# A transformer layer with routed experts on one Trainium2 core: the first group's scores spread over four projection chunks, and unread matmuls between the short TensorE jobs of the last chunk

## Chip, cores and metric

The kernel runs on one core of one Trainium2 chip. The metric is the device time of one launch in microseconds (us); the kernel before took 983.94 us (median of 3 runs, 983.84 to 986.07). In what follows PE is TensorE, PEld its weight loads, DVE is VectorE, ACT is ScalarE, POOL is GpSimd and SP is the engine that issues most DMAs.

## What is computed

One layer over 4 x 1024 tokens of width 256, in float32: attention with 16 heads of 16 columns, then a feed-forward in which each token goes to one of 8 experts.

```python
x = x + attn(layernorm(x), q_w, k_w, v_w, o_w)
#   q, k, v = projections; scores = q @ k.T / 4 - slope[h] * |i - j|, causal
#   out = softmax(scores) @ v; out @ o_w
x = x + ffn(layernorm(x))
#   eid = argmax(x @ centroids.T); alpha = sigmoid(<x, centroids[eid]>)
#   xln = layernorm(x) * ln_g[eid] + ln_b[eid]
#   x + alpha * (relu(xln @ w1[eid] + b1[eid]) @ w2[eid] + b2[eid])
```

## The kernel before

The tokens are cut into 8 chunks of 512 (`CH = 8`), two for each sequence. The program has four parts, and each engine has its own list of instructions, written out by hand; semaphores join them.

**Projections.** For chunk k = 0 to 7, DVE takes row statistics (L1073, L1077), POOL the reciprocal deviation (L703, L705), DVE the normalised rows (L1083), PE turns them (`turn`, 8 transposes, L1351) into PSUM banks 0 and 1, ACT copies them out (L887), and PE multiplies: four outputs of 128x512 for Q and K (L1418, banks 2 to 5, two matmuls each) and V (L1435, banks 6 and 7). Q and K are kept as three bfloat16 parts: ACT writes the first part (L895), DVE the remainder (`resid`, L1142, two buffers) and its bfloat16 copy, the second part (L1146), POOL the third (L716), SP stores all three to DRAM (L600). The first seven chunks hold nothing else.

**Scores and maxima.** A group is 4 heads of one sequence; there are 16. `load_group` (L576) brings a group's Q and K parts back by 13 DMAs. For each group 48 score blocks of 128 queries by up to 512 keys are made (12 steps of 4 heads, L1406, one matmul each), and DVE takes the maximum of each row: on the diagonal by an operation with a mask and a read of its accumulator (L1105), elsewhere by a reduction (L1108). For group 0 this is done ahead of the attention: 12 of its blocks stand between the projections of chunk 7, through banks 0 and 1; the other 36 follow when chunk 7 is done, through banks 0 to 3, with nothing between them. The maxima are split into parts by POOL (L733 to L741), turned by PE (L1450), copied by ACT (L918) and put by DMA beside the queries (`put_maxima`, L615).

**Attention.** For group n, PE makes transposed scores again with the maxima in them (L1459), ACT takes exp (L986), PE multiplies by V (L1478). Between these stand the 48 score blocks of group n + 1, whose PSUM banks come from a ring of three (7, 4, 5). From the fifth group on, finished chunks go through the output projection and the routing in the same stream. DVE starts the maxima of group 1 only when all Q and K parts are stored (L1159).

**The last chunk and the experts.** After group 15 the last two chunks are finished one short job at a time: transposes (L1351), output projection (L1519), affinities (L1539), rank matmuls (L1554 to L1558), list matmuls (`fill_list`, L1570 and L1571), tile numbers (L1593, L1594) and token ids (L1603), each waiting for ACT, DVE or POOL. POOL then gathers the tokens by DMA, and 39 tiles of 128 tokens go through their expert (L1711, L1721).

## Time and profile before

| | |
|---|---|
| median of the runs | 983.94 us |
| the profiled execution | 983.94 us, its span 981.8 us, 2.14 us outside the span |
| PE busy | 915.3 us, 93% of the span |
| DVE, ACT, POOL busy | 646.4, 516.4, 446.1 us |
| mean granted PE clock | 0.968 of full |
| start of chunk 0, chunk 4, chunk 7 on PE | 12.42, 58.73, 92.32 us |
| start of group 0's attention on PE | 123.81 us |
| first tile's tokens turned | 686.16 us |

A granted clock of 1.00 is 2.4 GHz and one of 0.50 is 1.2 GHz. Busy time of PE is modelled, so a stretch that reads as fully busy at half clock, or with 128x512 matmuls that wait for banks, isn't one in which PE is at its peak. The profile's line numbers are those of the kernel before.

### The profile page before, as it was taken

Reading aid. Unit: us, or ns where it says so; the run is one execution under the profiler, and the core shown is the slowest. Engines: PE = TensorE matmul, PEld = TensorE weight load, DVE = VectorE, ACT = ScalarE, POOL = GpSimd, SP = SyncE. Lnnn points to the kernel's source line nnn. Section 1 sums busy time; section 2 is a strip of 40 time slices with the busy share of each in tenths; the row PEclk is TensorE's granted clock in tenths of the full one; section 3 lists DMA queues with packets and bytes.
Section 4 is the critical chain, followed back from the end, with each engine's and each line's share of the span. In section 5 each row is a group of like instructions: output and inputs, shape, how many; then the busy total and the mean of one; then the engine's idle time right before and its main releaser. Section 6 shows DMA issues by size and latency. Waiting matters only on the chain.

```text
span 981.8 us, 19306 instructions
## 1 busy us (share of the span) xinstructions
PE 915.3 (93%) x6105; PEld 553.3 (56%) x6106; DVE 646.4 (66%) x2086; ACT 516.4 (53%) x869; POOL 446.1 (45%) x755
## 2 busy tenths in 40 slices
PE   5999899999999999999999999973999999999996
PEld 3665333333343444433444434353999999999995
DVE  5667988888888788888888887155334434444342
ACT  2444166676756666667567566824344344443440
POOL 4544223322248676666585776861122232232321
PEclk9999789999999999999999999985999999999998
DMA  7783654225650753456428505754812111111100
GB/s 231 178 257 139 130 67 57 44 35 67 89 65 21 114 67 57 76 68 89 79 32 132 67 19 134 286 144 109 295 47 64 39 44 57 47 56 34 44 25 0
DMA packets 68011, 88.53 MB, mean 90 GB/s; under 512 B 9899, under 2 KB 52254, under 8 KB 67746
## 3 DMA queue, kind: packets, MB, share of 16 engines
q1 hardware_dynamic: 62948, 75.04, 37.2%
q0 software_dynamic: 4992, 12.61, 4.3%
q8 instruction: 36, 0.59, 0.3%
q14 instruction: 35, 0.29, 0.1%
HBM read 63.88 MB, written 26.10 MB: 92 GB/s over the span
## 4 chain that ended last, share of the span: by engine, by line
PE 82%; DVE 12%; issue 2%; ACT 1%; DMA 1%; POOL 1%; POOLq 0%; DVEq 0%; ACTq 0%
PE ps L1711 14%; PE ps L1721 14%; PE ps L1478 13%; PE ps L1406 13%; PE ps L1459 10%; PE ps L1418 6%; DVE ps L1105 5%; PE ps L1351 5%; PE ps L1519 3%; PE ps L1435 3%; DVE mx L1108 3%; DVE st L1173 1%; DVE arena L1167 1%; DVE mx L1105 1%; ACT arena L986 1%
## 5 line engine op out<-in xcount | busy, mean ns | idle before, releaser
L986 ACT ACTIVATE arena<-ps 128x1024 f32<-128x1024 f32 (+3 forms) x384 | 295.9, 813 | 127.1 <-PE ps L1459 125.2
L1105 DVE CUSTOM_DVE_ANT_0 ps<-ps,maskF 128x512 f32<-128x512 f32 (+3 forms) x512 | 240.3, 514 | 40.4 <-PE ps L1406 36.6
L1406 PE MATMUL ps<-arena 99*128 99x512 bf16 (+3 forms) x768 | 233.6, 338 | 19.7 <-DVE mx L1105 11.3
L1406 PEld LDWEIGHTS ps<-arena 99*128 99x128 bf16 x768 | 73.5, 97 | 211.8 <-DVE mx L1105 87.7
L1459 PE MATMUL ps<-arena 102*128 102x512 bf16 (+3 forms) x768 | 190.3, 329 | 1.0 <-DVE mx L1105 0.7
L1108 DVE TENSOR_REDUCE mx<-ps 128x1 f32<-128x512 f32 x256 | 164.4, 685 | 27.9 <-PE ps L1406 26.0
L1478 PE MATMUL ps<-arena 128*32 128x512 f32 (+3 forms) x1536 | 163.7, 498 | 0.0
L795 POOL TENSOR_SCALAR_AFFINE_SELECT arena<-arena 128x512 f32<-128x512 f32 x128 | 81.3, 635 | 152.4 <-ACT arena L986 151.4
L1711 PEld LDWEIGHTS ps<-arena 128*128 128x128 f32 x1248 | 146.9, 194 | 3.5 <-issue 1.6
L1711 PE MATMUL ps<-arena 128*128 128x128 f32 x1248 | 147.2, 277 | 1.2 <-DVE arena L1313 1.2
L1721 PE MATMUL ps<-arena 128*128 x624 | 141.3, 380 | 0.0
L1042 ACT ACTIVATE arena<-ps,tabT 128x128 f32<-128x128 f32 x156 | 44.5, 368 | 161.5 <-PE ps L1711 161.5
L858 POOL DMA_INDIRECT arena<-packed_tokens,ids x39 | 40.2, 1031 | 195.2 <-DVE arena L1341 184.2
L1721 PEld LDWEIGHTS ps<-arena 128*128 128x128 f32 x624 | 115.5, 190 | 14.2 <-issue 0.2
L1321 DVE TENSOR_SCALAR arena<-ps,tabT 128x128 f32<-128x128 f32 x156 | 43.9, 344 | 106.7 <-PE ps L1711 106.7
L1459 PEld LDWEIGHTS ps<-arena 102*128 102x128 bf16 x768 | 69.0, 98 | 37.4 <-ACT arena L986 6.9
L1351 PE MATMUL ps<-identF,arena 128*128 128x128 f32 x398 | 62.9, 281 | 20.0 <-DVE arena L1083 9.7
L1050 ACT COPY arena<-arena 128x2048 f32 x39 | 74.0, 1899 | 10.9 <-SPq L673 9.0
L1105 DVE DVE_READ_ACCUMULATOR2_ANT mx<- 128x1 f32 x512 | 71.8, 140 | 0.0
L1351 PEld LDWEIGHTS ps<-identF,arena 128*128 128x128 f32 x398 | 48.9, 144 | 29.3 <-issue 20.4
L1478 PEld LDWEIGHTS ps<-arena 128*32 128x32 f32 x1536 | 30.3, 108 | 57.4 <-issue 40.6
L1418 PE MATMUL ps<-arena 128*128 128x512 f32 x128 | 58.8, 605 | 0.8 <-ACT arena L887 0.8
(154 smaller groups left out, 871.6 us busy)
## 6 DMA issues: line engine op xcount, KB each, us to landing
arena<-qk_parts SPq DMA_DIRECT2D x192, 128.0 KB
arena<-in_L_ffn_w_dram SPq DMA_DIRECT2D x16, 1024.0 KB, 10.9
qk_parts<-arena SPq DMA_DIRECT2D x32, 384.0 KB, 2.6
packed_tokens<-arena SPq DMA_DIRECT2D x8, 1026.0 KB, 7.9
arena<-in_L_attn_x_dram SPq DMA_DIRECT2D x16, 512.0 KB, 5.2
arena<-mrows SPq DMA_DIRECT2D x96, 4.0 KB, 1.8
b2r<-in_L_ffn_b_dram SPq DMA_DIRECT2D x1, 1024.0 KB
arena<-packed_tokens,ids POOLq DMA_INDIRECT x39, 3.4
```

Source lines behind the costliest of these rows:

```text
L795: pool.affine_select(out=block_cols, in_=block_cols, pattern=[[0, HG], [1, P]], compare_op=ALU.is_ge, fill=0.0, base=0, channel_multiplier ...
L986: act.activation(probs[s % 3][:, 2 * p:2 * p + 2, c:], ps[:, 2 * p:2 * p + 2, c:], ACT.Exp).then_inc(exp_s, 1)
L1050: act.copy(first[:, u], w_cols[:, bass.ds(e * EACH, DC * F)]).then_inc(first_s, 1)
L1105: dve.tensor_tensor_reduce(src, src, maskF[:, HALF - w:], 1.0, LOW, ALU.add, ALU.max, dst).then_inc(max_s, 1)
L1108: dve.tensor_reduce(dst, src, AX, ALU.max).then_inc(max_s, 1)
L1351: return pe.transpose(dst, src, identF[0:rows, 0:rows])
L1406: pe.matmul(ps[:, score_bank(n, s, h), 0:chunk_cols(s)], q_aug[u][0:KS, t // 4, h, (t % 4) * P:(t % 4 + 1) * P], k_aug[u][0:KS, h, c * HAL ...
L1418: mm = pe.matmul(ps[:, 2 + i, :], wqkv[:, i // 2, c, m:m + P], xnT[:, f, c], start=(c == 0), stop=(c == DC - 1))
L1459: mm = pe.matmul(ps[:, h, c:], k_aug[u][0:KE, h, kt * P:(kt + 1) * P], q_aug[u][0:KE, half, h, c:], start=True, stop=not (s in DIAG and st ...
L1478: mm = pe.matmul(ps[32 * h:32 * h + 32, 6, c:], v_grp[u][:, kt, h, :], probs[s % 3][:, h, c:], start=(kt == 0), stop=(s in (3, NS - 1)))
L1711: mm = pe.matmul(ps[:, 1 + b // 4, b % 4 * P:(b % 4 + 1) * P], first[:, u, c * F + b * P:c * F + (b + 1) * P], eT[:, u, c], start=(c == 0) ...
L1721: mm = pe.matmul(ps[:, 5 + u, 0:D], hT[:, b], w_cols[:, bass.ds(e * EACH + (DC * F + b * D), D)], start=(b == 0), stop=(b == FC - 1))
```

## The change

It has three parts.

1. Group 0's 48 score blocks are dealt out over chunks 4 to 7, 12 to each (`EARLY`, `EACH_CHUNK`): eight between the Q and K matmuls, four between those for V. Blocks 0 to 7 of a chunk use banks 0 and 1, blocks 8 to 11 banks 2 and 3. DVE's maxima of these blocks stand between its pieces of the projections; its row statistics and normalisation are cut into pieces of one of four rows and moved one chunk earlier. The run of 36 blocks behind chunk 7 is gone. The loops over chunks are written out. Group 1's load (13 DMAs) goes from behind chunk 7 to behind chunk 5.
2. The bfloat16 copy of the second part moves from DVE to ACT, in all eight chunks. PE's `turn` for the next chunk moves from ahead of both V jobs to between them, and ACT's copy of it likewise.
3. Matmuls that nothing reads (`run_on`: 128 columns of weights, 512 columns, bfloat16, into bank 6) are put between PE's jobs behind group 15: 58 of them at twelve places, the last 14 ahead of the first tile.

```diff
+EARLY = 4
+EACH_CHUNK = 48 // (CH - EARLY)
@@ score_bank
-        return h % 2 if s < 3 else h
+        i = (4 * s + h) % EACH_CHUNK
+        return i % 2 + (2 if i >= 8 else 0)
@@ SP
+                    if k == CH - 2 and i == 1:
+                        put_maxima(0, 0, 0)
+                if k == CH - 3:
+                    load_group(1, 1)
-            load_group(1, 1)
@@ ACT
+                first_part(0)
...
+                first_part(1)
+                second_part(0)
+                first_part(2)
+                second_part(1)
...
+                first_part(3)
+                second_part(2)
+                second_part(3)
+                copy_v(0)
+                if k < CH - 1:
+                    copy_xt(k + 2, 1 - f)
+                copy_v(1)
@@ DVE
+                if k < EARLY:
+                    row_sums(k + 1)
+                    normalise(k + 1)
+                    for i in range(4):
+                        residual_part(k, i)
+                    if k == EARLY - 1:
+                        row_sums(k + 2)
+                    return
...
+                for i in range(4):
+                    maxima(2 * i)
+                    maxima(2 * i + 1)
+                    residual_part(k, i)
+                    if k < CH - 1:
+                        normalise(k + 1, (i,))
+                for i in range(4):
+                    maxima(8 + i)
+                    if k < CH - 2:
+                        row_sums(k + 2, (i,))
@@ PE
+                    if at in (8, 9):
+                        pe.wait_ge(resid_s, 4 * k + at - 7)
+                    elif at >= 2:
+                        pe.wait_ge(max_s, first + at - 1)
...
+            def run_on(count):
+
+                for _ in range(count):
+                    pe.matmul(ps[:, 6, :], identB[:, :], onesB[:, :].unsqueeze(1).broadcast_to([P, 4, P]),
+                              start=True, stop=True)
...
             turn_output(NG - 1, 1)
+            run_on(5)
             turn_attention(CH - 1, 0)
             turn_attention(CH - 1, 1)
+            run_on(2)
...
             turn_affinity(CH - 2)
+            run_on(6)
             turn_y(CH - 1, 0)
             turn_y(CH - 1, 1)
+            run_on(2)
             affinity(CH - 1)
             turn_affinity(CH - 1)
+            run_on(3)
             rank(CH - 2)
+            run_on(3)
             fill_list(CH - 3)
+            run_on(3)
             rank(CH - 1)
             count_rows()
+            run_on(6)
             fill_list(CH - 2)
+            run_on(3)
             last_tiles()
             number_tiles()
+            run_on(8)
             fill_list(CH - 1)
+            run_on(3)
             choose_ids()
...
+            run_on(14)
             turn_tokens(0, 0, 1)
```

PE's instructions around the V matmuls of chunk 6 and the first projections of chunk 7, before:

```order
L1418 MATMUL ps<-arena 128x512
L1351 MATMUL ps<-identF,arena 128x128 [waits xn_s]
L1351 MATMUL ps<-identF,arena 128x128 x7
L1435 MATMUL ps<-arena 128x256 [waits v_sb]
L1435 MATMUL ps<-arena 128x256 x3
L1435 MATMUL ps<-arena 128x256 [waits v_sb]
L1435 MATMUL ps<-arena 128x256 x3
L1418 MATMUL ps<-arena 128x512 [waits resid_s,xt_sb]
L1406 MATMUL ps<-arena 128x512 [waits aug_in0,const_in]
```

And now, from the last projection of chunk 4 to the first of chunk 5 (L1691 is the projection, L1437 a score block, L1678 V, L1384 a transpose):

```order
L1691 MATMUL ps<-arena 128x512
L1437 MATMUL ps<-arena 128x256 [waits max_s]
L1678 MATMUL ps<-arena 128x256 [waits v_sb]
L1678 MATMUL ps<-arena 128x256
L1437 MATMUL ps<-arena 128x384 [waits resid_s]
L1678 MATMUL ps<-arena 128x256 x2
L1437 MATMUL ps<-arena 128x384 [waits resid_s]
L1384 MATMUL ps<-identF,arena 128x128 [waits xn_s,max_s]
L1384 MATMUL ps<-identF,arena 128x128 x7
L1678 MATMUL ps<-arena 128x256 [waits v_sb]
L1678 MATMUL ps<-arena 128x256
```

The transposes now stand between the two V jobs and wait for DVE's maxima too, and the score blocks stand in between.

ACT's instructions of one of the first chunks, before (L895 first part, L887 copy of the turned rows, L905 V):

```order
L895 ACTIVATE arena<-ps 128x512 [waits qk_ready] x4
L887 COPY arena<-ps 128x512 [waits xt_ready] x2
L905 COPY arena<-ps 128x4x64 [waits v_ready]
L905 COPY arena<-ps 128x4x64
L905 COPY arena<-ps 128x4x64 [waits v_ready]
L905 COPY arena<-ps 128x4x64
```

And now (L975 first part, L980 second part, L986 V, L890 the turned rows):

```order
L975 ACTIVATE arena<-ps 128x512 [waits qk_ready] x2
L980 CAST arena<-arena 128x512 [waits resid_s]
L975 ACTIVATE arena<-ps 128x512 [waits qk_ready]
L980 CAST arena<-arena 128x512 [waits resid_s]
L975 ACTIVATE arena<-ps 128x512 [waits qk_ready]
L980 CAST arena<-arena 128x512 [waits resid_s] x2
L986 COPY arena<-ps 128x4x64 [waits v_ready]
L986 COPY arena<-ps 128x4x64
L890 COPY arena<-ps 128x512 [waits xt_ready] x2
L986 COPY arena<-ps 128x4x64 [waits v_ready]
L986 COPY arena<-ps 128x4x64
```

The copy of the turned rows now stands behind two second parts and the first V copy.

PE's instructions now at the end of the last chunk's lists (L1560 the list matmuls, L1715 `run_on`, L1574 `last_tiles`, L1582 and L1583 `number_tiles`):

```order
L1560 MATMUL ps<-row_hot,col_hot 128x128
L1715 MATMUL ps<-onesB,identB 128x512 x3
L1574 MATMUL ps<-tiles_colB,beforeB 8x1 [waits afft_sb,tiles_s]
L1582 MATMUL ps<-past,list_tiles 128x39 [waits aff_sb,past_s]
L1583 MATMUL ps<-past,ones_rows 128x39
L1715 MATMUL ps<-onesB,identB 128x512 x8
L1559 MATMUL ps<-row_hot,col_hot 128x128 [waits rank_sb,hot_s]
```

The rows of L1715 are new; the others stand in the order they had.

## Rows read from the trace of the kernel before

**Rows 1.** The page, section 2: granted PE clock in 40 slices of 24.5 us.

```profile
PEclk9999789999999999999999999985999999999998
```

**Rows 2.** By stretch: length, busy PE, PEld, DVE, ACT, POOL, granted clock, DMA share, GB/s.

```profile
58.74:69.93 11.19, 11.19 (x42) 6.91 (x40) 9.25 (x23) 4.65 (x10) 5.27 (x6) 1.00 0.62 210
92.30:104.00 11.70, 11.70 (x42) 6.36 (x41) 9.57 (x29) 3.68 (x8) 4.63 (x4) 1.00 0.37 131
114.00:123.80 9.80, 8.03 (x16) 1.56 (x15) 9.77 (x27) 0.00 (x0) 0.00 (x0) 0.50 0.38 43
123.80:132.70 8.90, 8.89 (x35) 3.56 (x35) 6.45 (x24) 5.12 (x7) 2.75 (x8) 0.57 0.15 32
```

**Rows 3.** The chain of waits, 90 to 135 us: start, us, what.

```profile
92.48 0.86 PE ps L1418 x2
93.34 0.22 PE ps L1406
...
104.64 0.16 PE ps L1406
...
115.62 7.12 DVE mx L1108 x12
...
123.81 0.61 PE ps L1459
```

**Rows 4.** Timeline of DVE: start, us, line, idle before it.

```profile
78.88 0.88 DVE L1146 CAST arena<-arena 128x512 bf16<-128x512 f32 x1
...
82.96 1.38 DVE L1083 TENSOR_SCALAR arena<-arena,mv,rstd 128x256 f32<-128x256 f32 x4 [1.47 <-POOL rstd L705]
...
96.97 0.73 DVE L1105 CUSTOM_DVE_ANT_0 ps<-ps,maskF 128x512 f32<-128x512 f32 x1
97.61 0.68 DVE L1142 SCALAR_TENSOR_TENSOR arena<-ps,arena 128x512 f32<-128x512 f32 x1
98.33 0.43 DVE L1146 CAST arena<-arena 128x512 bf16<-128x512 f32 x1
```

**Rows 5.** Groups of ACT and POOL in chunks 0 to 6: count, busy, mean ns.

```profile
L887 ACT COPY arena<-ps 128x512 f32<-128x512 f32 x14 | 7.5, 593 | 0.0
...
L716 POOL TENSOR_TENSOR arena<-arena 128x512 bf16<-128x512 f32 x28 | 32.4, 1157 | 30.7 <-DVE arena L1146 30.7
```

**Rows 6.** Timeline of DVE: the statistics of chunk 5, and what they waited for.

```profile
58.80 1.41 DVE L1073 BATCH_NORM_STATS2 st<-arena 128x6 f32<-128x256 f32 x4 [2.41 <-DMA arena<-in_L_attn_x_dram]
```

**Rows 7.** The page, section 6: stores of the parts, KB each, us to landing.

```profile
qk_parts<-arena SPq DMA_DIRECT2D x32, 384.0 KB, 2.6
```

**Rows 8.** PE by single microseconds: busy time, instructions, granted clock, DMA.

```profile
110.00:111.00 1.00, 1.00 (x3) 0.96 1.18 145
...
131.00:132.00 1.00, 1.00 (x8) 0.80 0.58 186
...
646.00:647.00 1.00, 0.10 (x1) 1.00 1.05 359
...
657.00:658.00 1.00, 0.00 (x0) 0.53 0.08 28
```

**Rows 9.** Timeline of PE behind group 15, and the second tile.

```profile
652.93 1.04 PE L1351 MATMUL ps<-identF,arena 128*128 128x128 f32 x8
...
658.80 1.97 PE L1351 MATMUL ps<-identF,arena 128*128 128x128 f32 x8 [2.75 <-DVE arena L483]
...
672.09 0.29 PE L1570 MATMUL ps<-row_hot,col_hot 128*128 128x128 bf16 x1 [5.37 <-DVE row_hot L542]
...
673.66 0.31 PE L1571 MATMUL ps<-row_hot,col_hot 128*128 128x128 bf16 x1
...
696.85 3.73 PE L1711 MATMUL ps<-arena 128*128 128x128 f32 x32
```

**Rows 10.** The chain of waits from the ids to the first tile.

```profile
679.98 1.06 PE ps L1603 x4
...
688.01 5.33 PE ps L1711 x32
```

More of the change, by code:

```diff
@@ L1148, in _, with residual_part @@
[L1148 to L1152 removed]
+            def residual_part(k, i):
+                f, at = k % 2, 4 * k + i
+                dve.wait_ge(part1_s, at + 1)
+                after(dve, part3_s, at - 1)
+                dve.scalar_tensor_tensor(out=resid[:, i % 2], in0=ps[:, 2 + i, :],
+                                         scalar=HD ** -0.5 if i < 2 else 1.0, in1=parts[:, f, i, 0:HALF],
+                                         op0=ALU.mult, op1=ALU.subtract).then_inc(resid_s, 1)
```

256 lines of the change are left out of this document (131 added, 125 removed).

## The prediction, made before the changed kernel ran

> **What bounds the kernel now.** I read the clock and busy rows of the page first, then busy time by stretch over the first 133 us, then the chain of waits there, then the timelines of DVE, ACT and PE, and last the end of the attention by single microseconds. PE is the bound nearly everywhere, and its granted clock falls in two places only, 98 to 147 us and 638 to 687 us [rows 1]. Both are touched by the change.
>
> At the start three regimes follow each other [rows 2]. A plain chunk takes 11.19 us, all of it PE at full clock, with DVE at 9.25. Chunk 7, with 12 score blocks in it, is still PE without a gap, DVE at 9.57 in 11.70. Then come 36 blocks with nothing between them: there DVE is busy 9.77 of 9.80 us, PE waits for banks, and the clock stands at half. The chain says the same: projections and blocks in turn up to 104.80, then DVE (twelve reductions in a row for 7.12) up to 123.81 [rows 3]. So about 19 us go to DVE work with PE nearly unused, while beside each of chunks 4 to 6 DVE has some time left. The reader is to see that the same block costs PE 0.22 us for 512 columns when it stands between projections (93.34), but 0.59 us when DVE sets the pace (7.12 / 12).
>
> The idle share also costs clock: it fell at the end of the microsecond from 110, when PE had been waiting between short blocks, and came back within that from 131 [rows 8], so the first 7.6 us of attention, from 123.81, ran at half clock (0.57 in the mean from 123.8 to 132.7 [rows 2]).
>
> **The front, part by part.** In the new order the 48 blocks are paid by PE's rate. Plain chunk 11.19; blocks by columns at 0.22 per 512 [rows 3]:
> - chunk 4: four each of 512, 256, 384 columns, 4 x (0.22 + 0.11 + 0.165) = 1.98, so 13.2;
> - chunk 5: four each of 128, 384, 256, 4 x 0.33 = 1.3, so 12.5;
> - chunk 6: twelve of 512, 2.64, and one small transpose, so 13.9;
> - chunk 7: the old one took 104.80 - 92.48 = 12.32 [rows 3] with 1.98 of blocks in it; the new one has 512, 512, 128, again 1.98, and the transpose of the tables, which stood behind it: 12.45.
>
> Together 52.05. Chunk 4 starts at 58.74 as before (chunks 0 to 3 stay bound by PE, below), so attention starts at 110.8 in place of 123.81. I add 0.4 for stalls: 111.2, a gain of 12.6. That figure is near the floor of PE; the risk lies on one side.
>
> Does DVE keep up? A pair of 512-column blocks now costs it 0.64 + 0.64 (start to start from 96.97), 0.72 for the remainder (97.61 to 98.33) and one row of normalisation, 1.38 / 4 = 0.345 [rows 4]: 2.35 against PE's 2 x 1.08 = 2.16 (0.86 + 0.22 [rows 3]). The normalisation stands where the cast stood, at about the same price, and in chunk 7 DVE fell short by as little without holding PE. The lag is 0.2 per pair, 0.8 by the fourth pair of chunk 6, and the two banks allow about 0.75 of it. Over a chunk: 9.57 in chunk 7 [rows 2] had 12 maxima, 4 remainders and 4 casts; with 4 rows of normalisation for the casts and the statistics, 1.41 [rows 6] plus four short aggregates that I take at 0.4, it is 11.4, under 13.2. Chunk 6: 4 x 0.64 + 8 x 0.59 + 4 x 0.72 + 1.38 = 11.5, under 13.9. DVE is covered.
>
> ACT takes over 32 casts. The trace has no such operation on ACT; DVE's 0.43 [rows 4] is the lower end and ACT's own 512-column copy, 0.593 [rows 5], the near one, which I take; 0.88, the slow form on DVE, is the upper end. The work is 4 x 0.6 + 4 x 0.6 + 1.2 + 1.3 for V = 7.3 of 11.2 in a plain chunk. Its order matters more: the copy of the turned rows, for which PE's next chunk waits, is now behind the casts. From the end of the fourth projection: first part to 0.75, remainder on DVE to 1.6, cast to 2.2, V copy to 2.85, turned rows to 4.0; PE needs them after two V jobs and the turn, at 4.3. So 0.3 to 0.4 of slack, more where blocks stand in between. POOL (1.157 for each third part [rows 5], 4.6 a chunk) needs part 2, and with only two remainder buffers the remainder of i + 1 waits for the third part of i - 1: about 0.1 late in plain chunks, behind PE's own wait of one full chunk, so free.
>
> DMAs: the rows of chunk 5 landed only at 58.80 [rows 6], since they queued behind group 0's load; their statistics now stand at the end of chunk 3 and hold DVE until 60.6. The first block of chunk 4 is done at about 59.9 and the third one needs its maximum at 61.7; DVE gives it at 61.3. Just free. The same row shows that group 0's load, issued earlier on the same queue, is in by then. Group 1's 13 DMAs move ahead of chunk 6's stores; ACT next waits for stores of chunk 5, which are ahead of them.
>
> **Attention's start.** PE now arrives with the clock up. DVE may start group 1's maxima when the last parts have landed: the last third part is done about 0.8 before attention starts, the store takes 2.6 [rows 7], so 2.2 behind the start; then steps 0 to 2 of maxima take 6.2, to 8.4. Before, the clock was half for 7.6 us and PE left step 2 at 132.7, 8.9 behind the start, with DVE's last maximum of it at about 9.8. I take 1.4 gained; the bounds are 0 (the stores hold everything) and 3.8 (half of 7.6).
>
> **Behind group 15.** Clock lost at 657 [rows 8] after PE had sat 2.75 us for DVE, and half until the first tile. What full clock would give on the chain: transposes 1.97 to 1.04 and the affinities about 0.45 more, 1.37; the last list's 16 matmuls, 1.57 + 0.11 from first to last start to last end in their half-clock form (672.09 to 673.66), 0.83; the ids, 1.06 to about 0.55, 0.5; the first tile 5.33 against the 3.73 of the second [rows 9, 10], 1.6, and 0.25 for its transposes: 4.6 in all. The price: each unread matmul is 0.22 at full and 0.43 at half clock. Most stand in waits that hold them: 6 x 0.22 = 1.3 in the 2.75. But PE's wait for DVE's one-hot rows is 5.37 [rows 9] and gets 6 x 0.22 = 1.3, so I expect the clock to fall there. Then the list runs at half clock, three unread matmuls add 1.3 ahead of `last_tiles`, for which DVE waits with nothing to hide it, and that eats the 1.37. The eight that follow bring the clock back, about as the list is due (up to 1.6 late if not, I take 0.4). From the ids (679.98 + 1.06 [rows 10]) to the first tile's tokens at 686.16 there are 5 us, and 14 matmuls fill 3.0 of them at full clock, so I keep half of the last 1.85. Sum: 1.37 - 1.3 + 0.83 + 0.5 - 0.4 + 0.9 = 1.9. The ends: 4.6, and -2.5 (half clock throughout: 1.3 + 1.6 + 0.7 + 0.8 = 4.4 of overshoot, and only the 1.85 of the first tile gained).
>
> The Trainium skill, "TensorE: Matmul & The Clock Gate", Part 4: PE-mode transpose, says that transposes don't count as PE being busy for the clock. In the microsecond from 646 PE was busy for 0.10 and the work next to it is transposes, yet the clock stayed at 1.00 [rows 8]; so the row doesn't bear the page out. By the page the unread matmuls would be worth all of 4.6, by the row what I took.
>
> **Sum.** The profiled execution equals the median, 983.94 (span 981.8 and 2.14 outside). 983.94 - 12.6 - 1.4 - 1.9 = 968.0, which I predict; with each bound in turn, 964 to 974.
>
> **Rivals.**
> - *DVE becomes the bound in the woven chunks* (15%). For: 2.35 against 2.16 per pair, and every block waits for the maximum two before it. Against: chunk 7 as it was. If the lag is not absorbed and every pair takes DVE's time plus a handshake of 0.15, 16 pairs cost 0.34 each: +5.4, 973.4. The slow cast of rows 4 (0.88 beside a POOL subtraction) shows that the two engines can hold each other up, and the pieces of normalisation now stand beside those subtractions: 12 x 0.45 = 5.4, the same time by another way. The Trainium skill's "SBUF — State Buffer" states this as a lock on a shared port pair, and names casts and tensor_scalar. By that rule the time would be the same 973.4.
> - *The unread matmuls give nothing or cost* (20%): 968 + 2 to + 4, 970 to 972.
> - *The clock stays up behind group 15 almost everywhere* (12%): the rest of the 4.6, another 2.7: 965.3.
> - *Slower* (3%): ACT is late with the turned rows at each chunk's end. Place: the copy behind two casts and V; PE's next chunk waits for it. It decides when ACT is more than 0.35 late, and to be slower on the whole it must cost (12.6 + 1.4 + 1.9 + 3) / 7 = 2.7 us at each of seven ends: 987. Casts at 0.88 would bring only 1.1 more, less 0.35: 0.8 x 7 = 5.
>
> **How the numbers follow.** Forecast 50%, 966 to 970. The range to hold 8 in 10 takes in the first two rivals and most of the third: 964 to 974. A measurement can tell 0.3%, 3 us, from no change; only the last rival and sums of two others reach there: faster 0.96, same 0.02, slower 0.02.
>
> **What would show it.** Chunks 4 to 7 at 13.2, 12.5, 13.9 and 12.5 on PE, clock 1.00 through 111, no wait of PE for maxima above 0.3, attention at 111; DVE's first maximum of group 1 some 2 us later, released by a store; behind group 15 transposes at 1.04, a fall of the clock in the wait of 5 us, the first tile part slow. The forecast is wrong if PE waits at chunk starts for ACT, if blocks start over 1.2 us apart, or if `last_tiles` stands more than 2 us behind DVE.

## The result, and the profile after

The changed kernel takes 974.28 us (median of 4 runs, 971.65 to 976.62), against 985.01 for the kernel before, run on the same chip (4 runs, 983.84 to 986.18): a ratio of 0.9891, 95% interval 0.9862 to 0.9919. It is faster, by 10.7 us where I had forecast 15.9. The forecast of 968.0 was 6.3 us too low, and its range ended at 974, just under what was measured.

The profiled execution took 975.73 us (span 974.0, 1.73 outside). Against the kernel before, whose span was 981.8, the clock row (40 slices of 24.35 us) has one low place behind group 15 where [rows 1] has two, and the one at attention's start is down to a single 8.

```profile
PEclk9999989999999999999999999997999999999998
```

The woven chunks 4 to 7, by stretch, with the columns of [rows 2]:

```profile
59.91:74.91 15.00, 13.68 (x53) 7.28 (x52) 12.84 (x41) 6.79 (x14) 5.91 (x6) 1.00 0.70 243
74.91:88.70 13.79, 13.15 (x54) 7.29 (x54) 11.89 (x41) 6.79 (x14) 5.90 (x6) 1.00 0.45 153
88.70:103.42 14.72, 14.41 (x55) 7.87 (x54) 12.78 (x30) 6.90 (x16) 6.99 (x11) 1.00 1.08 172
103.42:116.05 12.63, 12.63 (x47) 6.99 (x47) 9.31 (x19) 5.85 (x13) 4.58 (x4) 1.00 0.39 138
```

They take 15.00, 13.79, 14.72 and 12.63 us, 56.14 together, where I had 13.2, 12.5, 13.9 and 12.45. Only in the last is PE busy without a gap. Attention starts at 116.05 instead of 123.81 [rows 3]. The timeline of PE names the gaps: at 63.90 PE waits for a maximum, and at 71.95, 85.84 and 100.36 its transposes wait for the rows that DVE normalises (the number in brackets is the idle time ahead, and what ended it).

```profile
63.90 0.39 PE L1437 MATMUL ps<-arena 99*128 99x512 bf16 x1 [0.82 <-DVE mx L1121]
...
71.95 1.06 PE L1384 MATMUL ps<-identF,arena 128*128 128x128 f32 x8 [0.50 <-DVE arena L1106]
...
85.84 1.06 PE L1384 MATMUL ps<-identF,arena 128*128 128x128 f32 x8 [0.55 <-DVE arena L1106]
...
100.36 1.06 PE L1384 MATMUL ps<-identF,arena 128*128 128x128 f32 x8 [0.31 <-DVE arena L1106]
```

Behind the first gap stands a DMA. The timeline of DVE has the statistics of chunk 5 at 61.38, where [rows 6] had 58.80:

```profile
61.38 1.41 DVE L1092 BATCH_NORM_STATS2 st<-arena 128x6 f32<-128x256 f32 x4 [4.19 <-DMA arena<-in_L_attn_x_dram]
```

Behind the others stands the length of one row of normalisation. DVE's groups from 60 to 105 us give its mean (busy us, mean ns), and the timeline shows one of the twelve beside POOL's subtraction of the third part:

```profile
L1106 DVE TENSOR_SCALAR arena<-arena,mv,rstd 128x256 f32<-128x256 f32 x12 | 8.1, 679 | 0.0
```

```profile
80.08 1.15 POOL L712 TENSOR_TENSOR arena<-arena 128x512 bf16<-128x512 f32 x1 [2.21 <-ACT arena L980]
80.14 1.25 DVE L1106 TENSOR_SCALAR arena<-arena,mv,rstd 128x256 f32<-128x256 f32 x1
```

The row starts 0.06 us behind the subtraction and ends at 81.39, 0.16 behind its end at 81.23. Another comes later into its subtraction:

```profile
82.08 1.16 POOL L712 TENSOR_TENSOR arena<-arena 128x512 bf16<-128x512 f32 x1 [0.84 <-ACT arena L980]
...
82.89 0.49 DVE L1106 TENSOR_SCALAR arena<-arena,mv,rstd 128x256 f32<-128x256 f32 x1
```

It ends at 83.38, 0.14 behind the subtraction's end. Eight of the twelve rows are longer than 0.41: they start 0.06 to 0.81 behind a subtraction and take 1.25 to 0.49, and whatever the start, they end 0.14 to 0.16 behind its end. If a row only ran at a lower rate beside POOL, one that started early would have less left to do when POOL is done, and would end sooner behind it than one that started late. So a held row stands until POOL is done.

At attention's start DVE's first maximum of group 1 waits for the last store of the parts and PE waits for DVE, and a microsecond later the clock falls. These are DVE's timeline, PE's timeline, and the busy time by single microseconds (length, PE, PEld, DVE, ACT, POOL, granted clock, DMA):

```profile
118.22 0.70 DVE L1121 CUSTOM_DVE_ANT_0 ps<-ps,maskF 128x512 f32<-128x512 f32 x1 [1.33 <-DMA qk_parts<-arena]
```

```profile
119.04 0.39 PE L1437 MATMUL ps<-arena 99*128 99x512 bf16 x1 [1.25 <-DVE mx L1121]
119.78 0.22 PE L1447 MATMUL ps<-identB,mparts 128*48 128x128 bf16 x1 [0.35 <-DVE mx L1121]
```

```profile
118.00:119.00 1.00, 0.00 (x0) 0.00 (x0) 0.78 (x3) 0.68 (x1) 0.93 (x3) 1.00 0.00 0
...
120.00:121.00 1.00, 0.79 (x5) 0.26 (x6) 1.00 (x5) 0.66 (x2) 0.00 (x0) 0.63 0.00 0
121.00:122.00 1.00, 1.00 (x4) 0.56 (x5) 0.80 (x4) 0.41 (x1) 0.00 (x0) 0.50 0.02 4
...
127.00:128.00 1.00, 0.94 (x13) 0.39 (x11) 1.00 (x8) 0.72 (x2) 0.19 (x1) 0.95 1.08 109
```

Behind group 15 the clock stayed up longer and then fell in the wait for the one-hot rows, 4.00 where [rows 9] has 5.37. Counted from the turn of group 15's first maxima, which lets the same work be compared, it fell at 54.0 us where before it fell at 41.8. This is PE's timeline:

```profile
652.57 1.09 PE L1384 MATMUL ps<-identF,arena 128*128 128x128 f32 x8 [1.46 <-DVE arena L482]
...
664.61 0.29 PE L1559 MATMUL ps<-row_hot,col_hot 128*128 128x128 bf16 x1 [4.00 <-DVE row_hot L541]
...
666.29 1.49 PE L1715 MATMUL ps<-onesB,identB 128*128 128x512 bf16 x3
667.71 0.16 PE L1574 MATMUL ps<-tiles_colB,beforeB 8*8 8x1 bf16 x1
...
669.38 3.59 PE L1715 MATMUL ps<-onesB,identB 128*128 128x512 bf16 x8
672.76 0.31 PE L1559 MATMUL ps<-row_hot,col_hot 128*128 128x128 bf16 x1
...
681.86 3.81 PE L1777 MATMUL ps<-arena 128*128 128x128 f32 x32 [1.18 <-DVE arena L1346]
```

The three unread matmuls ahead of L1574 cost 1.42 at half clock, and DVE stood 1.09 for their sake; the eight ahead of the last list took 3.4 from start to start, and DVE's addition of that list waited 1.62. What came back is the first tile, 3.81 for 5.33 [rows 10]. Counted from the same turn, the token ids start at 65.6 where before they started at 64.7: up to the ids, the filled waits brought nothing on balance.

### The profile page after: what moved, and what is told of

The parts are those of the page before. It is cut to its first block, busy times and chain, and to the rows that moved or that the text cites. A ratio compares the mean times of both kernels' runs of the same rounds, so it can differ in the third digit from the quotient of the medians.

```text
span 974.0 us, 19295 instructions
## 1 busy us (share of the span) xinstructions
PE 918.8 (94%) x6163; PEld 552.9 (57%) x6164; DVE 633.6 (65%) x2054; ACT 532.8 (55%) x901; POOL 445.8 (46%) x755
## 4 chain that ended last, share of the span: by engine, by line
PE 79%; DVE 13%; DMA 2%; issue 2%; ACT 2%; POOL 1%; POOLq 0%; DVEq 0%; ACTq 0%
PE ps L1777 14%; PE ps L1787 14%; PE ps L1477 13%; PE ps L1437 13%; PE ps L1458 10%; DVE ps L1121 6%; PE ps L1384 4%; PE ps L1691 4%; PE ps L1508 3%; DVE mx L1124 2%; DMA arena<-in_L_attn_x_dram 2%; PE ps L1678 1%; DVE arena L1106 1%; DVE st L1206 1%; DVE arena L1200 1%
## 5 line engine op out<-in xcount | busy, mean ns | idle before, releaser
L1437 PE MATMUL ps<-arena 99*128 99x512 bf16 (+3 forms) x768 | 230.3, 332 | 19.4 <-DVE mx L1121 12.1
L1437 PEld LDWEIGHTS ps<-arena 99*128 99x128 bf16 x768 | 73.4, 96 | 209.6 <-DVE mx L1121 86.9
L1384 PE MATMUL ps<-identF,arena 128*128 128x128 f32 x398 | 61.9, 277 | 15.7 <-DVE arena L1106 10.9
L1691 PE MATMUL ps<-arena 128*128 128x512 f32 x128 | 63.6, 619 | 0.8 <-ACT arena L890 0.8
L1384 PEld LDWEIGHTS ps<-identF,arena 128*128 128x128 f32 x398 | 47.8, 142 | 24.0 <-issue 11.3
## 6 DMA issues: line engine op xcount, KB each, us to landing
arena<-in_L_ffn_w_dram SPq DMA_DIRECT2D x16, 1024.0 KB, 11.4
```

The costliest lines, as they stand in the source:

```text
L1384: return pe.transpose(dst, src, identF[0:rows, 0:rows])
L1437: pe.matmul(ps[:, score_bank(n, s, h), 0:chunk_cols(s)], q_aug[u][0:KS, t // 4, h, (t % 4) * P:(t % 4 + 1) * P], k_aug[u][0:KS, h, c * HAL ...
L1691: mm = pe.matmul(ps[:, 2 + i, :], wqkv[:, i // 2, c, m:m + P], xnT[:, f, c], start=(c == 0), stop=(c == DC - 1))
```

## The experiments

To compare profiles I cut each into stretches with the same work: from the first score block of group 0 to attention's first matmul; from there to the turn of group 1's first maxima in step 6 of group 0; and from the turn of group 15's first maxima to the end of the span. What lies between the last two took 473.6 to 474.0 us wherever both marks were read. The medians of the kernel before on the chips of these comparisons are 984.64 to 985.72, so a difference in us from the changed kernel's 974.28, which comes from another comparison, can be off by about 1; the ratios are each to the kernel before beside it. Profiled execution of each, in us:

| kernel | first block | to attention | to group 1's turn | last stretch |
|---|---|---|---|---|
| before | - | - | 17.86 | 366.5 |
| changed | 60.76 | 55.29 | 19.24 | 365.0 |
| e1 no unread | 60.32 | 55.80 | 16.91 | 368.8 |
| e2 before, unread | - | - | 18.37 | 365.8 |
| e3 one column | 61.00 | 52.58 | 15.87 | 366.8 |
| e4 other form | 60.68 | 56.79 | 18.26 | 364.1 |
| e5 rows early | 60.79 | 54.29 | 18.26 | 365.7 |
| e6 parts' wait late | 60.03 | 55.26 | 15.74 | 364.0 |
| e7 pieces between | 60.02 | 54.21 | 19.25 | 365.1 |
| e8 warm start | 57.33 | 55.55 | 18.24 | 364.0 |
| e9 tail counts | 60.09 | 55.42 | 16.90 | 365.0 |
| e10 cast on DVE | 59.56 | 57.66 | 17.74 | 364.9 |
| e11 all, e9's tail | 57.30 | 52.11 | 15.73 | 365.1 |
| e12 rows and pieces | 61.04 | 52.10 | 19.25 | 364.8 |
| e13 tail filled | 60.84 | 55.28 | 19.24 | 362.2 |
| e14 all | 57.28 | 52.10 | 15.74 | 362.2 |
| e15 before, warm | - | - | 18.50 | 366.8 |

### The unread matmuls: all out (e1), and alone on the kernel before (e2)

```diff
-                for _ in range(count):
+                for _ in range(0):
```

> The changed kernel without any of its 58 unread matmuls; the rest as it is. My theory: behind group 15 they gained 1.56 us net in the profile (second expert tile 7.51 earlier against 5.95 to 6.24 at the end of group 15), so this run takes 974.3 + 1.6 = 975.9, first expert tile at 5.3 again. Rival A, they are worth the whole 4.6 us of half clock: 979. Rival B, their overshoot in front of the table of tiles and the last list costs what they bring: 974 or below.

Measured: 976.61 us (974.48 to 977.21), ratio to before 0.9908, interval 0.9895 to 0.9921. 2.3 us above the changed kernel.

e2 puts `run_on` and its calls, word for word, into the kernel before.

> The kernel before with the 58 unread matmuls alone, at the same places. My theory: parts of the change add up, so it gains the same 1.6 us behind group 15 and nothing elsewhere: 985.0 - 1.6 = 983.4. Rival: the gain is bigger when DVE and PE meet at other moments (the clock stays up in the wait for the one-hot rows): 980.5. Other rival: no gain, 985.

Measured: 983.21 us (980.92 to 984.61, 9 runs), ratio 0.9977 (0.9966 to 0.9987), against a median of before of 985.60: 2.4 less. In the last stretch the three profiles without them (before, e1, e15) have 366.5 to 368.8, median 366.8; the ten with the counts as the change has them (e2 to e8, e10, e12 and the changed kernel) 364.0 to 366.8, median 364.9. The difference of the medians is 1.9, and both experiments fit 1.6 better than 4.6 or nothing.

### Whether POOL's subtraction stretches the rows (e3, e4, e7), and the cast (e10)

e3 cuts the subtraction to one column:

```diff
-                    pool.tensor_tensor(parts[:, f, i, 2 * HALF:], resid[:, i % 2], parts[:, f, i, HALF:2 * HALF],
+                    pool.tensor_tensor(parts[:, f, i, 2 * HALF:2 * HALF + 1], resid[:, i % 2, 0:1], parts[:, f, i, HALF:HALF + 1],
```

> The changed kernel with the subtraction of the third part on POOL cut from 512 columns to 1 (the rest of the third part is left at zero, so this leaves out part of the split; one memset on DVE is added ahead of the first rows). My theory: POOL's subtraction stretches the pieces of normalisation on DVE; without it they fall from a mean of 0.68 us to about 0.41, PE's waits of 0.50, 0.55 and 0.31 before its transposed rows in chunks 4 to 6 go, chunks 5 and 6 take 13.2 and 14.3, and the time is 974.3 - 1.4 = 972.9. The wait for the rows of chunk 5 at about 61 us stays. Rival: DVE is behind by its volume of work, not by contention: the pieces stay at 0.68, the waits stay, 974.

Measured: 971.36 us (969.85 to 971.68), ratio 0.9855 (0.9840 to 0.9869). DVE's groups from 60 to 105 us, against 679 ns above:

```profile
L1106 DVE TENSOR_SCALAR arena<-arena,mv,rstd 128x256 f32<-128x256 f32 x12 | 4.8, 403 | 0.0
```

The waits of 0.50, 0.55 and 0.31 are gone and the first block reaches attention in 52.58 in place of 55.29. DVE's volume of work is the same, so the rival falls. The gain was twice what I expected, and part of it is at attention's start (15.87): with short subtractions the last parts leave POOL earlier.

e4 writes the row in another form:

```diff
-                    ins = dve.tensor_scalar(xn[:, f, t], x_in[:, f, t], mv[:, f, t, 0:1], rstd[:, f, t:t + 1],
-                                            ALU.subtract, ALU.mult)
+                    ins = dve.scalar_tensor_tensor(out=xn[:, f, t], in0=x_in[:, f, t], scalar=mv[:, f, t, 0:1],
+                                                   in1=rstd[:, f, t:t + 1].broadcast_to([P, D]),
+                                                   op0=ALU.subtract, op1=ALU.mult)
```

> The changed kernel with the normalisation written as scalar_tensor_tensor with the reciprocal deviation as a broadcast operand in place of tensor_scalar with two scalars; same values. My theory: the remainder, of this form with 512 columns, takes 0.72 whether POOL subtracts or not, so a row of 256 takes about 0.45 and is not stretched: chunks 4 to 6 lose the same waits as with the short subtraction, plain chunks are PE's anyway, 974.3 - 1.2 = 973.1. Rival: this form is stretched as well or is 0.6 by itself, then nothing is gained: 974 to 975.

Measured: 975.37 us (975.18 to 975.54), ratio 0.9901 (0.9887 to 0.9915). My theory on the form fell. The timeline of this kernel shows the row at 0.48 by itself and at 1.38 beside a subtraction:

```profile
79.09 0.48 DVE L1106 SCALAR_TENSOR_TENSOR arena<-arena,mv,rstd 128x256 f32<-128x256 f32 x1
80.97 1.16 POOL L712 TENSOR_TENSOR arena<-arena 128x512 bf16<-128x512 f32 x1 [2.21 <-ACT arena L980]
81.03 1.38 DVE L1106 SCALAR_TENSOR_TENSOR arena<-arena,mv,rstd 128x256 f32<-128x256 f32 x1
```

The remainder, of the same form, is not held (0.68 or 0.69 each, also where a subtraction runs beside it), and its difference is that one of its two tensors comes from PSUM. The Trainium skill says so in "SBUF — State Buffer", Who interferes with whom: VectorE and GpSimd share one pair of ports as a lock, and a VectorE instruction with two inputs in SBUF meets a GpSimd instruction that reads SBUF, besides the copies, casts and tensor_scalar. Both halves of that rule agree with the rows here. I had used the half on tensor_scalar in the prediction and had not looked at the other before this run.

e7 keeps the form and moves the row:

```diff
                 for i in range(4):
                     maxima(2 * i)
-                    maxima(2 * i + 1)
-                    residual_part(k, i)
                     if k < CH - 1:
                         normalise(k + 1, (i,))
+                    maxima(2 * i + 1)
+                    residual_part(k, i)
```

> The changed kernel with each row of normalisation put between the two maxima of its projection instead of behind the remainder; DVE has the same instructions. My theory: there it starts before POOL's subtraction of the part before (in the trace the subtraction runs about 1.2 to 2.4 us behind the end of a projection, the row would stand at 0.1 to 0.5), so it takes 0.41 and not 0.68, as with the subtraction of one column: mean below 0.5, chunks 4 to 6 shorter by 1.4 in all, 974.3 - 2 = 972.3. Rival: DVE's order drifts against POOL's and the pieces meet the subtraction there as well: mean 0.6 or more, no gain, 974.

Measured: 973.70 us (970.58 to 977.84, 6 runs), ratio 0.9887 (0.9868 to 0.9907). The times alone can't tell it from the changed kernel; the profile can. The mean of the row falls to 427 ns, the three waits are gone, and the blocks reach attention 1.1 earlier (54.21). It is not the whole 2.7 of e3, since in chunk 4, where DVE catches up after the late rows, PE now waits 0.97 and 0.66 for maxima.

```profile
L1106 DVE TENSOR_SCALAR arena<-arena,mv,rstd 128x256 f32<-128x256 f32 x12 | 5.1, 427 | 2.9 <-POOL rstd L706 2.9
```

e10 gives the cast back to VectorE, behind its remainder:

```diff
 (ScalarE's second_part)
-                    act.wait_ge(resid_s, 4 * k + i + 1)
-                    act.copy(parts[:, f, i, HALF:2 * HALF], resid[:, i % 2]).then_inc(part2_s, 1)
+                    pass
 (VectorE's residual_part)
+                dve.wait_ge(resid_s, at + 1)
+                dve.tensor_copy(parts[:, f, i, HALF:2 * HALF], resid[:, i % 2]).then_inc(part2_s, 1)
```

> The changed kernel with the cast of the second part back on VectorE, behind its remainder, as before the change; the blocks stay dealt out. My theory: DVE then has 0.43 to 0.88 more per projection (the cast is of the kind that POOL's subtraction holds up), some 2.8 in place of 2.35 per pair, and becomes the bound in chunks 4 to 7: 16 x 0.4 = 6 us more, 980. Rival: DVE has room in the second half of each chunk, PE waits only a little more: 976.

Measured: 975.56 us (973.69 to 978.32, 6 runs), ratio 0.9906 (0.9890 to 0.9922): 1.3 above the changed kernel, where the rival had 2 and my theory 6. The blocks take 57.66 to attention, 2.4 more. What I had overlooked is where the row then stands. POOL's subtraction waits for the cast, so with the cast on DVE the row runs ahead of it or holds POOL (at 79.14 a subtraction takes 1.25 for 1.15), and its mean is 407 ns. The cast isn't held here either, 427 ns; in the kernel before, where it stood beside the subtraction of the part before, it took 635 in the same stretch. So of the 0.43 that the cast's move takes off DVE per projection, 0.27 (679 less 407) came back as a held row.

### The rows of chunk 5 (e5), and with the pieces (e12)

```diff
-                if b < B - 1:
+                k = 2 * b + f
+                if b < B - 1 and k != 3:
                     sp.wait_ge(xn_s, 2 * b + f + 1)
                     load_x(b + 1, f)
-                k = 2 * b + f
                 if k == 2:
                     for g in range(2):
                         sp.wait_ge(parts_out[g], 64)
+                    sp.wait_ge(xn_s, 4)
+                    load_x(2, 1)
                     load_group(0, 0)
```

> The changed kernel with the load of chunk 5's rows issued ahead of the 13 loads of group 0 (some 50 to 40 us, behind a wait for the normalisation of chunk 3, which is done by then) instead of one chunk later. My theory: DVE's statistics of chunk 5 at the end of chunk 3 no longer wait until 61.4, PE's wait of 0.8 to 1.5 us for the maximum at 64 goes, and all of the time in front of attention moves by 0.8 to 1.3: 973.3. Rival: group 0's load then lands later and PE's first score block waits for it instead, from 60.9 on: no gain, 974.3 or more.

Measured: 974.47 us (973.80 to 977.51), ratio 0.9900 (0.9887 to 0.9914). In the profile the statistics start at 57.14, the wait at 64 is gone, and so is 1.0 us up to attention (54.29). The first block started at 60.79 as before, so group 0's load is not late. In the times nothing of it is seen; alone it is lost in their spread, and I count it as shown by the profile only.

> The changed kernel with the rows of chunk 5 loaded ahead of group 0 and the rows of normalisation between the maxima, nothing else. My theory: these two are the whole excess of the woven chunks: first block to attention 55.3 to 52.3 us, no wait of PE above 0.3 in them; attention's start loses its 1.25 and part of the clock as before; 974.3 - 3 = 971.3. Rival: one of the waits was cover for the other and something else (VectorE's volume, ScalarE's copies) takes 1 to 2 us of it back: 54, 973.

Measured: 969.69 us (968.04 to 972.76), ratio 0.9834 (0.9821 to 0.9848). 52.10 from the first block to attention, and no wait of PE in it that its timeline shows. The two edits gave 1.0 and 1.1 alone and give 3.2 together, so each had covered a part of the other. What is left in the woven chunks is 0.5 over the forecast (worked out below).

### Attention's start (e6)

```diff
             dve.tensor_copy(centP[:, :, 0:E], centT).then_inc(cent_s, 1)
-            for f in range(2):
-                dve.wait_ge(parts_out[f], 64 * B)
...
                             if s == at and out[0] >= 0 and h == 2:
+                                if out == (0, 0):
+                                    for f in range(2):
+                                        dve.wait_ge(parts_out[f], 64 * B)
                                 sum_reciprocals(*out)
```

> The changed kernel with DVE's wait for the last stores of the parts moved from ahead of group 1's maxima to ahead of the reciprocals of group 0's first half. My theory: the maxima start with the first blocks of group 1 instead of 2.2 us behind attention's start, PE's waits of 1.25 and 0.35 go and the clock does not fall at 120: 1.6 plus some 6.5 us at half clock, which cost 1 to 3 (before, 7.6 us of it): 974.3 - 2.6 = 971.7. Rival A: only the waits go and the clock falls anyway, since DVE sets the pace of the first steps: 973. Rival B: DVE's maxima of group 1 are the bound of group 0 in any case and start-up is caught up later: 974.

Measured: 971.04 us (970.27 to 971.53), ratio 0.9861 (0.9846 to 0.9875), 3.2 below the changed kernel where I had 2.6. PE's wait of 1.25 is gone, and the clock is 1.00 in every microsecond from 117 to 131. Group 1's turn comes 15.74 behind attention's start. e1 and e9 tell the two causes apart: there the wait is as in the changed kernel, but in their profiled executions the clock did not fall between attention's start and that turn, and both took 16.9. So the wait costs 1.2 and the fall of the clock, where it comes, up to 2.3 more (19.24). Three other profiles with that wait (e4, e5, e8) have the clock at half for some 3 us in place of 7, and 18.2 to 18.3.

### The start (e8, and e15 on the kernel before)

```diff
+            pool.memset(onesB[:, :], 1.0).then_inc(warm, 1)
             pool.memset(neg_half[:, :], -0.5)
...
+            pe.wait_ge(warm, 1)
+            for _ in range(24):
+                pe.matmul(ps[:, 6, :], onesB[:, :], onesB[:, :].unsqueeze(1).broadcast_to([P, 4, P]),
+                          start=True, stop=True)
             pe.wait_ge(ident_in, 16)
```

> The changed kernel with 24 more unread matmuls ahead of the first transposes, from 1.5 us on, while PE waits for the first normalised rows until 9.6 us. My theory: chunk 0 runs at full rate from its first matmul on (16 matmuls of the projections took 9.89 us from 12.26, 8.6 to 9.0 in other profiles, of which 5.6 us at a spacing of 0.85 instead of 0.49), and the transposes ahead of it halve as well: 3 to 3.8 us less, 971, and the times of single runs lie closer together. Rival A: chunk 0 is slow because its weights and rows share the start's DMA traffic, or the granted clock of 1.00 is right: no change, 974.3. Rival B: the unread ones overrun 9.6 us and delay the first transposes: gain of 2 or less.

Measured: 970.58 us (970.55 to 971.59), ratio 0.9859 (0.9845 to 0.9873): 3.7 less. PE's timeline of chunk 0's projections, of the changed kernel and of this one:

```profile
12.26 9.89 PE L1691 MATMUL ps<-arena 128*128 128x512 f32 x16 [0.77 <-ACT arena L890]
```

```profile
1.07 7.55 PE L1390 MATMUL ps<-onesB 128*128 128x512 bf16 x24 [1.07 <-POOL onesB L689]
9.73 1.07 PE L1385 MATMUL ps<-identF,arena 128*128 128x128 f32 x8 [1.12 <-DVE arena L1107]
11.62 7.10 PE L1696 MATMUL ps<-arena 128*128 128x512 f32 x16 [0.82 <-ACT arena L891]
```

The same 16 matmuls take 7.10, as in chunk 1 (7.03), and the transposes ahead of them 1.07 for 1.94. That is full against half rate, though the granted clock reads 1.00 for both.

> The kernel before with the 24 unread matmuls ahead of the first transposes alone. My theory: the slow start is in both kernels and is no part of the change: its projections of chunk 0 fall from 8.6 to 7.1 for 16 matmuls and its transposes halve, 2.2 to 3.5 us: 985.0 - 2.8 = 982.2. Rival: the kernel before hides it, since VectorE sets the time of the 36 blocks ahead of attention and these end when they end: 984.5 or more.

Measured: 980.95 us (980.32 to 985.20, 6 runs), ratio 0.9950 (0.9937 to 0.9964), 4.8 less than before's 985.72. The rival falls: the kernel before has that cost too. The gain is more than the 2.8 that I expected, and where the rest comes from stays open, since the profile of this kernel is of an execution without the gain. Its profiled execution was its slowest (985.20) and shows the risk. There the unread matmuls were done earlier and PE waited 2.02 for the first rows, not 1.12; the clock fell at 10.6, and chunk 0 ran at half rate after all:

```profile
1.06 6.69 PE L1357 MATMUL ps<-onesB 128*128 128x512 bf16 x24 [1.06 <-POOL onesB L688]
9.77 1.14 PE L1352 MATMUL ps<-identF,arena 128*128 128x128 f32 x8 [2.02 <-DVE arena L1084]
11.67 9.97 PE L1423 MATMUL ps<-arena 128*128 128x512 f32 x16 [0.77 <-ACT arena L888]
```

### Behind group 15 (e9, e13)

```diff
-            run_on(6)
+            run_on(23)
             fill_list(CH - 2)
-            run_on(3)
+            run_on(0)
             last_tiles()
+            run_on(7)
             number_tiles()
-            run_on(8)
+            run_on(10)
             fill_list(CH - 1)
-            run_on(3)
+            run_on(2)
             choose_ids()
```

> The changed kernel with other counts of unread matmuls behind the last affinities: 23 in place of 6 in the wait of 4 us for the one-hot rows, 0 in place of 3 ahead of the job that the table of tiles waits for, 7 new ones between it and the numbering of the tiles, 10 in place of 8 ahead of the last list, 2 in place of 3 ahead of the ids. My theory: the clock stays up from 640 to the first tile, DVE no longer waits 1.09 for the table nor 1.62 for the last list, and the ids come 2.5 earlier: from the last turned maxima (609.0 in the profile of the changed kernel) to the end 362.5 in place of 365.0, 971.8. Rival: the ids wait for DVE's chain whatever PE's clock is, gain 1 or less; other rival: 23 overrun the wait because the clock is half in it, and it gets slower by up to 3.

Measured: 973.18 us (970.18 to 975.06), ratio 0.9877 (0.9860 to 0.9893). The clock stayed at 1.00 from 632 to 675, the wait of 4.00 shrank to 0.33 and the ids came 2.7 earlier as counted from group 15's turn (62.9 for 65.6). Yet the last stretch is 365.0 as it was. What this profile has less than the changed kernel's (972.78 for 975.73) lies in chunk 0 and at attention's start, which the edit doesn't touch. The fall had moved: PE had little from 672.6 on, waiting for the gathered rows, and the first tile ran at half clock. By the microsecond, and PE's timeline:

```profile
673.00:674.00 1.00, 0.00 (x0) 0.00 (x0) 0.00 (x0) 0.31 (x1) 0.70 (x2) 1.00 0.72 218
...
676.00:677.00 1.00, 0.83 (x4) 0.86 (x5) 0.02 (x1) 0.00 (x0) 0.00 (x0) 0.50 0.52 185
```

```profile
676.17 6.58 PE L1778 MATMUL ps<-arena 128*128 128x128 f32 x32 [1.18 <-DVE arena L1346]
```

So e13 fills that wait too:

```diff
-            run_on(14)
+            run_on(22)
             turn_tokens(0, 0, 1)
+            run_on(5)
```

> The changed kernel with the other counts of unread matmuls behind the last affinities, and further 22 in place of 14 in the wait for the first gathered rows and 5 new ones between the first tile's transposes and its matmuls. My theory: the clock stays at full from 640 on, the first tile takes 3.8 in place of 6.6 and starts when VectorE has the tokens: from the last turned maxima to the end 362 in place of 365, 974.3 - 3.5 = 970.8. Rival: the 22 overrun the gather or the 5 the tokens and the clock's return is paid back: 973 as with the other counts alone.

Measured: 970.80 us (969.58 to 973.01), ratio 0.9847 (0.9833 to 0.9860). The last stretch is 362.2, the first tile takes 3.81, and the gathered rows are waited for 0.23 instead of 1.93:

```profile
677.54 0.44 PE L1384 MATMUL ps<-identF,arena 128*128 128x128 f32 x2 [0.23 <-DMA arena<-packed_tokens,ids]
...
679.16 3.81 PE L1778 MATMUL ps<-arena 128*128 128x128 f32 x32
```

### All together (e11, e14)

e11 has the edits of e5, e6, e7, e8 and e9 in one kernel; e14 has e13's tail in place of e9's.

> The changed kernel with the five edits together: rows of chunk 5 ahead of group 0's load, rows of normalisation between the maxima, DVE's wait for the parts late, the other counts in the tail, and 24 unread matmuls ahead of the first transposes. My theory: the causes are separate and add up: woven chunks from the first block to attention 55.3 to 52.6 (as with the subtraction of one column), attention's start 3.5 less as with the late wait, start 3.5 less, tail 2.5 less: 974.3 - 2.7 - 3.4 - 3.6 - 2.5 = 962. Rival: they cover for each other, since the wait at attention's start is for stores whose time hangs on the front, and the clock falls elsewhere: 965 to 968.

Measured: 965.69 us (964.36 to 966.16), ratio 0.9797 (0.9785 to 0.9810). The front did what was expected (52.11 and 15.73), the tail gave nothing (365.1), and its first tile took 6.71: e9's fault again. The rival named this time, 965 to 968, and of its two causes the second, the clock's fall elsewhere; the edits of the front did not cover for each other.

> All five edits (rows of chunk 5 early, pieces between the maxima, the parts' wait late, tail counts with the gather's wait filled, unread matmuls ahead of the first transposes). My theory: the same front as in the run of all together, and the first tile at full clock: 965.7 - 2.9 = 962.8, with single runs within 1 us. Rival: something behind the first tile (its weights, the later gathers) takes it back: 965.

Measured: 962.85 us (962.73 to 962.93), ratio 0.9770 (0.9756 to 0.9783). It is the fastest version, 11.4 below the changed kernel and 22.9 below before's 985.72 in the same comparison. Its clock row has no low slice:

```profile
PEclk9999999999999999999999999999999999999998
```

## Why the prediction was wrong, and where it was right

The profiled execution was 7.7 us above the forecast (975.73 against 968.0); the median of the runs 6.3. By the forecast's own steps:

| step | forecast | measured | off by |
|---|---|---|---|
| chunk 4 starts | 58.74 | 59.91 | 1.2 |
| chunks 4 to 7, with stalls | 52.45 | 56.14 | 3.7 |
| attention's start | -1.4 | +1.4 | 2.8 |
| groups | 0 | +0.1 | 0.1 |
| behind group 15 | -1.9 | -1.5 | 0.4 |
| outside the span | 2.14 | 1.73 | -0.4 |

**The main mechanism was right.** The blocks are paid at PE's rate between projections, and chunk 7, where neither late rows nor normalisation come in, took 12.63 for a forecast of 12.45. Most of that difference is a misreading: I counted the old chunk 7 from 92.48, where [rows 3] begins, though PE began it at 92.32, so it took 12.48 and not 12.32. With the two faults taken out (e12), first block to attention took 52.10. Worked from my chunks it is 52.05 less 0.85 for the projection ahead of the first block, 51.2, with 0.4 of stalls 51.6. In the changed kernel the prediction's own sign of being wrong stands in PE's timeline: blocks over 1.2 us apart, at 61.84 and 63.90, and at 80.70 and 81.97.

**The step that failed first: "The normalisation stands where the cast stood, at about the same price".** Its place was right and its price was not. The rows took 0.68 in the mean in place of 0.41, because they now meet POOL's subtraction. My rival had this mechanism, with 0.45 a piece, and I gave it 15%. That its 973.4 lies 0.9 from the median is in part luck: it priced the rows at 5.4 where they and the late rows together cost 3.2 (e12), and the rest of the miss came from chunk 0 and attention's start, which it did not have. [Rows 4] had the mechanism, in the 0.88 of the cast; what I did not ask is which instruction POOL is running at the moment at which each piece is due. The answer was in the order of work: ScalarE casts while DVE takes the next remainder, and both end at about the same time, so POOL's subtraction and DVE's row start together (80.08 and 80.14). With the cast on DVE the row follows the cast at once and meets only the first 0.2 of the subtraction (e10); with the cast on ScalarE nothing orders the two. 12 x 0.27 = 3.3 us of DVE time became 1.4 us of PE's direct waits, and with the late rows 3.2 (e12).

**The step "Just free" failed.** I took the landing at 58.80 over from [rows 6]. The rows landed at 61.38, since their load was issued 0.6 later (50.23 for 49.66) and took 11.1 us for 9.1, in a stretch where the DMA engines are all busy (share 1.09 and 1.10). A term whose margin is 0.4 us must not rest on a landing time from a saturated stretch.

**The step on attention's start gained nothing, and in the profiled execution lost 1.4.** I had seen that DVE could begin only about 2.2 us behind the start, and it did (118.22 against 116.05). What I left out is PE behind it: 1.25 and 0.35 of waiting, and then the loss of a clock that had arrived at full. The bounds went from 0 to 3.8 of gain; nothing kept the loss out. The size of the loss is of this execution: the nine profiles with the same instructions there (the changed kernel, e1, e4, e5, e7 to e9, e12, e13) have 16.9 to 19.25, the middle one 18.26, against 17.86 before, by how long the clock was at half. So the net lies between 1.0 gained and 1.4 lost. e6 shows a gain of 2.1 (17.86 to 15.74) once the wait is moved, so the 1.4 was reachable, by an edit that the change did not make.

**Behind group 15 the net was right by luck.** Three things went as told: transposes 1.09 for 1.97, the fall of the clock in the wait for the one-hot rows, and DVE 1.09 behind for the three unread matmuls. The eight ahead of the last list cost more (1.62 where I took 0.4), and the first tile gave more (1.52 where I took half of 1.6). Up to the start of the ids my terms come to 0.5 of gain, and it was a loss of 0.9 (65.6 for 64.7 from group 15's turn); from there on they come to 1.4, and it was a gain of 2.4. The two errors cancel. A reading was off too: I wrote that the clock was lost after PE had sat 2.75 us, but that wait began at 656.05 and the clock fell at 657.1, 1.0 into it. And the one microsecond at 1.00 beside transposes (646 in [rows 8]), from which I chose between 4.6 and 1.9, is no test of whether transposes keep the clock up; no run here tests them alone. The 4.6 that I gave as the upper end is what e13's counts bring against the profiles without unread matmuls: 366.8 less 362.2.

**"Chunks 0 to 3 stay bound by PE" was right but chunk 0 isn't a constant.** Its 16 matmuls took 8.56 in the profile before and 9.89 in this one, without any change to them; other profiles without unread matmuls at the start have 8.55 (e10) to 10.06. The length follows the moment at which the clock comes up. The views print 1.00 from the start, but the first entry in the trace's list of clock changes is one to full speed at 15.3 us in the kernel before and in e10 (8.56 and 8.55), at 16.3 in e6 and e7 (9.02), at 17.9 in the changed kernel (9.89) and at 18.3 in e12 (10.06). So 1.2 us of the miss is no effect of the change.

The rival of ScalarE's lateness did not happen: its cast takes 0.61, and no gap of PE in the chunks was ended by it but the first of all, 0.77 ahead of chunk 0, which the kernel before has too. Whether the waits for ScalarE would appear with DVE's faults removed is answered by e12, where none did.

Still open: why the time of a single run of the changed kernel spreads over 5 us. Three places can differ by 1.5 to 2.8 us each from profile to profile (chunk 0, attention's start, the last stretch), and with all three filled the runs lie within 0.2 us (e14). That fits, and so does the mean granted clock of the changed kernel's four runs: 0.988 in the two long ones (975.73 and 976.62), 0.993 and 0.994 in the two short ones (972.83 and 971.65). But where the clock fell was seen in profiles of different kernels and not in two profiles of one.

## What to carry to other kernels

When a piece of work moves to another engine, check what it had been keeping apart: list, for each DVE piece with its data in SBUF, what POOL runs at that moment, and put the piece where POOL waits. Where PE waits again and again ahead of dense matmuls, fill the waits with matmuls that nothing reads up to and with the last one: the counts of e9, which left the last open, moved the fall of the clock to it and brought the last stretch nothing beyond what the change's own give, and e13, which filled it, brought 2.8. Filling a part isn't worthless, though: the change's counts gave 2.3 (e1) and 2.4 (e2). A wait that guards memory belongs right ahead of the first write to that memory, not at the border between two phases.

## What the runs showed of the hardware that I had not expected

- The granted clock reads 1.00 in chunk 0 while its 128x512 float32 matmuls run at half rate: 3 in the microsecond from 15 and 4 in the one from 18, and 9.89 us for 16 of them against 7.10 in e8. In the trace the first change of the clock, to full, stands at 17.9. In these profiles the first microseconds are to be judged by the spacing of matmuls.
- A DVE instruction met by POOL's is not slowed but stopped: a row of 0.41 took 1.25 when it came 0.06 behind a subtraction of 1.15, and 0.49 and 0.54 when it came 0.8 behind its start; each ended 0.14 to 0.16 behind the subtraction. Both forms of it are stopped, 0.48 to 1.38 in the other one.
- In e15 the clock fell at 10.6, behind 6.7 us of dense matmuls and a wait of 2.02; in e8 and e14, with waits of 1.12 and 1.07 at that place, it stayed up. That the length of the wait decides is not shown: e1 and the changed kernel have waits of 1.26 and 1.25 at attention's start, and the clock fell only in the second.
